# Masked dots in PSUM, and a sum of heads shared by POOL and PE, in the expert stage of a two-layer gated block

## The diff under test

The product of mask and dots goes to a PSUM tensor of two banks, `masked`, one head at a time, and `weigh` reads it from there; the exponential is written to `picked`, where before it replaced the grid. Scores beyond the 1024 experts are pushed down by 1e30 where they are below the eighth best, which makes their exponential zero, and one instruction multiplies them with the last dot for all four heads. POOL adds heads 0 and 1, and heads 2 and 3; PE adds the two sums as it transposes them, by accumulation in PSUM, and the fold of the last columns is done once for each of the two. Short results (the eights of best scores, the reciprocal deviation) go to PSUM too, and the transposes of a normalised tile stand one step earlier. Banks are dealt out anew; stage one changes in its banks alone. The diff is cut to its core, with less indentation:

```diff
-banks = [ctx.enter_context(nc.psum_tensor(f"bank{i}", [P, BANK], F32)) for i in (0, 1)]
+masked = ctx.enter_context(nc.psum_tensor("masked", [P, HID], F32))
         table_dots = ctx.enter_context(nc.psum_tensor("table_dots", [P, HID], F32))
-banks += [None, None]
+banks = [masked[:, 0:BANK], masked[:, BANK:HID], table_dots[:, 0:BANK], table_dots[:, BANK:HID]]
...
+simB, yB = banks[6], banks[7]
+x_top = masked[:, 0:HEADS * TOP].rearrange("p (h k) -> p h k", k=TOP)
+c_top = masked[:, HEADS * TOP:2 * HEADS * TOP].rearrange("p (h k) -> p h k", k=TOP)
+top = masked[:, 2 * HEADS * TOP:3 * HEADS * TOP].rearrange("p (h k) -> p h k", k=TOP)
+rstd_row = masked[:, 3 * HEADS * TOP:3 * HEADS * TOP + 1]
+below_top = masked[:, BANK:BANK + HEADS * PAIRS].rearrange("p (h k) -> p h k", k=PAIRS)
+least = sb("least", [P, 2, HEADS])
...
-def sum_pairs(s, q, pairs):
-    for h in pairs:
+def sum_heads(s, r):
+    for h in (0, 2):
         pool.wait_ge(b["act"], HEADS * s + h + 2)
-        pool.tensor_tensor(picked[:, q, h], picked[:, q, h], picked[:, q, h + 1], ALU.add)\
+        pool.tensor_tensor(picked[:, r, h], picked[:, r, h], picked[:, r, h + 1], ALU.add)\
             .then_inc(b["sum1"], 1)
-def sum_rest(s, q):
-    pool.wait_ge(b["sum1"], 2 * s + 2)
-    pool.tensor_tensor(picked[:, q, 0], picked[:, q, 0], picked[:, q, 2], ALU.add)\
-        .then_inc(b["sum2"], 1)
 def step_b(t, q, live):
     if 3 in live:
-        sum_pairs(t - 3, 1 - q, (0,))
+        sum_heads(t - 3, 1 - q)
     if 0 in live:
         ln_rstd(pool, q, t, b["ve"], b["rstd"])
-    if 3 in live:
-        sum_pairs(t - 3, 1 - q, (2,))
-        sum_rest(t - 3, 1 - q)
     if 1 in live:
         grids(t - 1, 1 - q)
...
 def pick(s, r, h):
     if h == 0:
         dve.wait_ge(b["dots"], s + 1)
-        wait(dve, b["st"], 2 * (s - 1))
+        dve.wait_ge(b["far"], s + 1)
+    else:
+        dve.wait_ge(b["zz"], HEADS * s + h)
     dve.wait_ge(b["grid"], HEADS * s + h + 1)
-    least = top[:, r, h, TOP - 1:TOP]
-    dve.scalar_tensor_tensor(out=picked[:, r, h, 0:HID], in0=grid[:, r, h, 0:HID], scalar=least,
+    dve.scalar_tensor_tensor(out=masked[:, :], in0=grid[:, r, h, 0:HID], scalar=least[:, r, h:h + 1],
                              in1=table_dots[:, :], op0=ALU.is_ge, op1=ALU.mult).then_inc(b["pick"], 1)
-    dve.scalar_tensor_tensor(out=picked[:, r, h, HID:GRID], in0=grid[:, r, h, HID:GRID], scalar=least,
-                             in1=table_dots[:, HID - 1:HID].to_broadcast([P, PAIRS]),
-                             op0=ALU.is_ge, op1=ALU.mult).then_inc(b["pick"], 1)
 def weigh(s, r, h):
     dve.wait_ge(b["ex"], HEADS * s + h + 1)
-    dve.tensor_tensor(picked[:, r, h], picked[:, r, h], grid[:, r, h], ALU.mult).then_inc(b["zz"], 1)
+    dve.wait_ge(b["pick"], (HEADS + 1) * s + h + 1 + (h == HEADS - 1))
+    dve.tensor_tensor(picked[:, r, h, 0:HID], masked[:, :], picked[:, r, h, 0:HID], ALU.mult)\
+       .then_inc(b["zz"], 1)
+def weigh_far(s, r):
+    dve.wait_ge(b["ex"], HEADS * (s + 1))
+    dve.tensor_tensor(picked[:, r, :, HID:GRID], picked[:, r, :, HID:GRID],
+                      table_dots[:, HID - 1:HID].unsqueeze(2).to_broadcast([P, HEADS, PAIRS]), ALU.mult)\
+       .then_inc(b["pick"], 1)
 def step_b(t, q, live):
     f, p, s, r = t - 1, t - 2, t - 3, 1 - q
     L, F, B1, B2, FIN = (k in live for k in range(5))
+    if B1:
+        pick(p, q, 0)
+        dve.wait_ge(b["e8"], p + 1)
+        dve.tensor_reduce(zsum[:, q], e8[:, q].rearrange("p (h k) -> p h k", k=TOP), AX.X, ALU.add)\
+           .then_inc(b["z"], 1)
+        weigh(p, q, 0)
     if FIN:
         dve.wait_ge(b["y"], t - 3)
-        dve.scalar_tensor_tensor(out=x_at(t - 4), in0=banks[6][:, 0:D], scalar=gate[:, 2:3],
+        dve.scalar_tensor_tensor(out=x_at(t - 4), in0=yB[:, 0:D], scalar=gate[:, 2:3],
                                  in1=x_at(t - 4), op0=ALU.mult, op1=ALU.add).then_inc(b["x"], 1)
     if L:
         dve.wait_ge(a["x"], t + 1)
         ln_stats(dve, x_at(t), q, t + T, b["ve"])
     if B1:
-        pick(p, q, 0)
-        dve.wait_ge(b["e8"], p + 1)
-        dve.tensor_reduce(zsum[:, q], e8[:, q].rearrange("p (h k) -> p h k", k=TOP), AX.X, ALU.add)\
-           .then_inc(b["z"], 1)
         pick(p, q, 1)
         dve.wait_ge(b["z"], p + 1)
         dve.reciprocal(rz[:, q], zsum[:, q]).then_inc(b["rz"], 1)
+        weigh(p, q, 1)
+    if B2:
+        for h in (0, 2):
+            dve.wait_ge(b["sum1"], 2 * s + h // 2 + 1)
+            dve.tensor_reduce(picked[:, r, h, HID - 1:HID], picked[:, r, h, HID - 1:GRID], AX.X, ALU.add)\
+               .then_inc(b["last"], 1)
+    if B1:
         pick(p, q, 2)
+        weigh_far(p, q)
+        weigh(p, q, 2)
         pick(p, q, 3)
+        weigh(p, q, 3)
+    if L:
+        if isinstance(t, int) and t == 0:
+            dve.wait_ge(a["tqs"], T)
+        if B1:
+            dve.wait_ge(b["zz"], HEADS * (p + 1))
+        dve.wait_ge(b["rstd"], t + 1)
+        dve.tensor_copy(rstd_row, rstd[:, q:q + 1]).then_inc(b["row"], 1)
+    if F:
+        if B1 and not L:
+            dve.wait_ge(b["zz"], HEADS * (p + 1))
+        held(dve, b["simS"], f + 1)
+        for h in range(HEADS):
+            first, second = h * NK, BANK // 2 + h * NK
+            dve.max(x_top[:, h], simS[:, r, first:first + NK])
+            dve.max(top_y[:, r, h], simS[:, r, second:second + NK])
+            last = dve.max(c_top[:, h], simS[:, r, first + NX:first + NK])
+        last.then_inc(b["mx"], 1)
     if L:
         if isinstance(t, int) and t < 2:
             dve.wait_ge(a["xT"], T)
         wait(dve, b["xT"], t - 1)
-        ln_apply(dve, xn[:, q], x_at(t), q, t, b["rstd"], b["xn"])
-    if B1:
-        weigh(p, q, 0)
-    if B2:
-        dve.wait_ge(b["sum2"], s + 1)
-        dve.tensor_reduce(tail[:, r:r + 1], picked[:, r, 0, HID - 1:GRID], AX.X, ALU.add)\
-           .then_inc(b["tail"], 1)
-    if B1:
-        weigh(p, q, 1)
-    if B2:
-        dve.wait_ge(b["tail"], s + 1)
-        dve.tensor_copy(picked[:, r, 0, HID - 1:HID], tail[:, r:r + 1]).then_inc(b["last"], 1)
-    if F:
-        held(dve, b["simS"], f + 1)
-        for h in range(HEADS):
-            first, second = h * NK, BANK // 2 + h * NK
-            dve.max(top_x[:, r, h], simS[:, r, first:first + NK])
-            dve.max(top_y[:, r, h], simS[:, r, second:second + NK])
-            last = dve.max(top_c[:, r, h], simS[:, r, first + NX:first + NK])
-        last.then_inc(b["mx"], 1)
-    if B1:
-        weigh(p, q, 2)
+        dve.wait_ge(b["row"], t + 1)
+        dve.scalar_tensor_tensor(out=xn[:, q], in0=x_at(t), scalar=mv[:, q, 0:1],
+                                 in1=rstd_row.to_broadcast([P, D]), op0=ALU.subtract, op1=ALU.mult)\
+           .then_inc(b["xn"], 1)
     if F:
         dve.wait_ge(b["mx"], f + 1)
-        wait(dve, b["ex"], HEADS * (f - 1))
         y = top_y[:, r].unsqueeze(2).to_broadcast([P, HEADS, TOP, TOP])
         dve.tensor_tensor(cand[:, r].rearrange("p h (i j) -> p h i j", j=TOP),
-                          top_x[:, r].unsqueeze(3).to_broadcast([P, HEADS, TOP, TOP]), y, ALU.add)\
+                          x_top.unsqueeze(3).to_broadcast([P, HEADS, TOP, TOP]), y, ALU.add)\
            .then_inc(b["cand"], 1)
+        wait(dve, b["ex"], HEADS * (f - 1))
         dve.tensor_tensor(grid[:, r, :, HID:GRID].rearrange("p h (i j) -> p h i j", j=TOP),
-                          top_c[:, r].unsqueeze(3).to_broadcast([P, HEADS, TOP, TOP]), y, ALU.add)\
-           .then_inc(b["cand"], 1)
-        held(dve, b["cand"], 2 * f + 2)
+                          c_top.unsqueeze(3).to_broadcast([P, HEADS, TOP, TOP]), y, ALU.add)\
+           .then_inc(b["edge"], 1)
+        held(dve, b["cand"], f + 1)
         for h in range(HEADS):
-            last = dve.max(top[:, r, h], cand[:, r, h])
+            last = dve.max(top[:, h], cand[:, r, h])
         last.then_inc(b["t8"], 1)
-    if B1:
-        weigh(p, q, 3)
-    if F:
         dve.wait_ge(b["t8"], f + 1)
-        dve.tensor_scalar(nm[:, r], top[:, r, :, 0], -1.0, None, ALU.mult).then_inc(b["nm"], 1)
+        dve.tensor_scalar(nm[:, r], top[:, :, 0], -1.0, None, ALU.mult).then_inc(b["nm"], 1)
+        dve.tensor_copy(least[:, r], top[:, :, TOP - 1]).then_inc(b["least"], 1)
+        dve.wait_ge(b["edge"], f + 1)
+        dve.tensor_tensor(below_top, grid[:, r, :, HID:GRID],
+                          top[:, :, TOP - 1:TOP].to_broadcast([P, HEADS, PAIRS]), ALU.is_lt)\
+           .then_inc(b["below"], 1)
+        dve.wait_ge(b["nm"], f + 1)
         wait(dve, b["e8"], f - 1)
-        dve.tensor_tensor(d8[:, r].rearrange("p (h k) -> p h k", k=TOP), top[:, r],
-                          top[:, r, :, 0:1].to_broadcast([P, HEADS, TOP]), ALU.subtract).then_inc(b["d8"], 1)
+        dve.tensor_tensor(d8[:, r].rearrange("p (h k) -> p h k", k=TOP), top,
+                          nm[:, r].unsqueeze(2).to_broadcast([P, HEADS, TOP]), ALU.add).then_inc(b["d8"], 1)
+        dve.wait_ge(b["below"], f + 1)
```

(140 more changed lines are left out.)

5 lines of the change are left out of this document (removed).

## The program it belongs to

```python
# hidden_states: tokens x 256; keys: 4 heads x 64 keys x 2 x 64
q = jnp.einsum('btd,ed->bte', hidden_states, W_q)
q = q.reshape(b, t, 2, h, n).transpose(2, 0, 1, 3, 4)
sim = jnp.einsum('pbthn,hkpn->pbthk', q, keys)
scores_xy, idx_xy = jax.lax.top_k(sim, K)        # K = 8, for each of the two halves
sx, sy = (scores_xy[0], scores_xy[1])
ix, iy = (idx_xy[0], idx_xy[1])
all_scores = (sx[..., :, None] + sy[..., None, :]).reshape(b, t, h, K * K)
all_idx = (ix[..., :, None] * nk + iy[..., None, :]).reshape(b, t, h, K * K)   # nk = 64
scores, pk = jax.lax.top_k(all_scores, K)
indices = jnp.take_along_axis(all_idx, pk, axis=-1)
de = down_embed[indices]      # 1024 experts: a larger index gives the last one
ue = up_embed[indices]
w = jax.nn.silu(jnp.einsum('btd,bthkd->bthk', hidden_states, de) * jax.nn.softmax(scores, axis=-1))
experts_states = jnp.einsum('bthk,bthkd->btd', w, ue)
dense = jnp.einsum('bti,di->btd', jax.nn.silu(jnp.einsum('btd,id->bti', hidden_states, W_up)), W_down)
return dense + experts_states
```

## Baseline

| | before |
|---|---|
| time, median of 3 | 798.25 us (796.39 to 801.81) |
| span of the profiled execution | 796.8 us |
| PE busy | 666.5 us, 84% |
| VectorE (DVE) busy | 599.3 us, 75% |
| POOL busy | 472.1 us, 59% |
| ScalarE (ACT) busy | 388.6 us, 49% |
| mean granted TensorE clock | 0.900 |

### Profiler output for the unedited kernel

One profiled execution on the slowest core, in us unless ns is written; L12 is line 12 of the kernel. 1 busy time (PEld: TensorE's weight loads), 2 busy tenths in 40 slices (PEclk: granted clock), 3 DMA queues, 4 the chain that ended last, 5 costly groups with the idle time before them and its releaser, 6 DMA issues.

```text
span 796.8 us, 13109 instructions
## 1 busy us (share of the span) xinstructions
PE 666.5 (84%) x3588; PEld 546.7 (69%) x3589; DVE 599.3 (75%) x1435; ACT 388.6 (49%) x750; POOL 472.1 (59%) x428
## 2 busy tenths in 40 slices
PE   6898397988777887777886799999835999999994
PEld 5785174676555676555675678888625899999993
DVE  3786999999999999999999358899854455545540
ACT  3442575765666765666766445555510333223321
POOL 2114678766787666787677416777621555566551
PEclk9999789988889988889989799999955999999998
DMA  6522000000000000000000065656020111111120
GB/s 235 198 76 67 0 1 0 1 1 1 0 0 0 0 0 0 0 0 0 0 1 0 1 232 185 197 171 225 22 69 13 38 52 54 55 52 47 46 48 8
DMA packets 19729, 41.73 MB, mean 52 GB/s; under 512 B 4014, under 2 KB 12207, under 8 KB 19057
## 3 DMA queue, kind: packets, MB, share of 16 engines
q1 hardware_dynamic: 14400, 26.24, 10.2%
q0 software_dynamic: 3312, 8.13, 3.7%
q10 hardware_dynamic: 1984, 6.98, 2.5%
HBM read 37.14 MB, written 5.11 MB: 53 GB/s over the span
## 4 chain that ended last, share of the span: by engine, by line
PE 49%; DVE 28%; issue 13%; DMA 5%; POOL 2%; ACT 1%; DVEq 1%; SPq 0%; POOLq 0%; ACTq 0%
PE bank L1294 8%; DVE region L592 7%; DVE region L584 7%; PE bank L1160 6%; PE bank L1104 5%; PE table_dots L1280 4%; DMA region<-tokens,index_in 4%; DVE xn L347 3%; PE bank L1280 3%; PE bank L1153 3%; PE bank L1212 2%; PE bank L1043 2%; PE bank L1214 2%; DVE region L586 2%; PE bank L1194 2%
## 5 line engine op out<-in xcount | busy, mean ns | idle before, releaser
L431 POOL TENSOR_TENSOR region<-region 128x1024 f32<-128x1024 f32 x64 | 153.9, 2434 | 10.0 <-ACT region L928 10.0
L592 DVE TENSOR_TENSOR region<-region 128x1088 f32<-128x1088 f32 x64 | 156.8, 2452 | 0.0
L352 POOL TENSOR_TENSOR rstd<-ve,neg_half 128x1 f32<-128x1 f32 x71 | 39.3, 554 | 166.8 <-DVE ve L343 166.8
L901 ACT ACTIVATE region<-region,rz 128x1088 f32<-128x1088 f32 x64 | 75.2, 1201 | 64.4 <-DVE region L592 64.4
L440 POOL TENSOR_TENSOR region<-region 128x1088 f32<-128x1088 f32 x32 | 81.4, 2546 | 30.9 <-ACT region L901 30.9
L1294 PE MATMUL bank<-region 128*128 x368 | 83.4, 380 | 0.8 <-DVE region L822 0.8
L1104 PE MATMUL bank<-region 128*128 128x256 f32 x256 | 82.0, 479 | 0.8 <-DVE xs L600 0.8
L584 DVE SCALAR_TENSOR_TENSOR region<-region,table_dots 128x1024 f32<-128x1024 f32 x64 | 81.3, 1271 | 1.0 <-issue 0.8
L1153 PE MATMUL bank<-ident,region 128*128 128x128 f32 x128 | 28.2, 393 | 56.6 <-DVE region L630 56.6
L1294 PEld LDWEIGHTS bank<-region 128*128 128x128 f32 x368 | 68.1, 190 | 9.5 <-issue 1.2
L1104 PEld LDWEIGHTS bank<-region 128*128 128x128 f32 x256 | 61.9, 250 | 18.0 <-issue 6.7
(11 more groups left out here) (197 smaller groups left out, 1476.0 us busy)
## 6 DMA issues: line engine op xcount, KB each, us to landing
region<-in_w SPq DMA_DIRECT2D x32, 512.0 KB, 4.8
ctxb<-in_ctxT SPq DMA_DIRECT2D x32, 128.0 KB, 2.1
xs<-in_x SPq DMA_DIRECT2D x16, 128.0 KB, 2.3
tokens<-xs SPq DMA_DIRECT2D x16, 128.0 KB, 4.4
region<-in_demb ACTq DMA_DIRECT2D x1, 1024.0 KB, 4.9
region<-in_wup ACTq DMA_DIRECT2D x1, 1024.0 KB, 4.7
region<-in_wdn ACTq DMA_DIRECT2D x1, 1024.0 KB, 5.5
region<-in_uemb ACTq DMA_DIRECT2D x1, 1024.0 KB, 4.8
```

What stands on the lines that cost most here:

```text
L431: pool.tensor_tensor(grid[:, r, h, 0:HID].rearrange("p (a b) -> p a b", b=NK), simS[:, r, h * NK:h * NK + NX].unsqueeze(2).to_broadcast([P ...
L592: dve.tensor_tensor(picked[:, r, h], picked[:, r, h], grid[:, r, h], ALU.mult).then_inc(b["zz"], 1)
L901: act.activation(picked[:, q, h], picked[:, q, h], ACT.Silu, scale=rz[:, q, h:h + 1])\
```

## A guess before measuring

PE was taken to set the pace: 19.8 us plus 1.97 for transposes, less up to 1.7, plus order costs, gives 21.2 us per tile. Saving 2.7 us over some 16 tiles gives 753 us, 8 in 10 between 737 and 774.

## Measured

Change in run time: -11.4%.

The kernel takes 708.79 us (median of 4, 705.68 to 710.32) against 797.5 us before; the ratio is 0.8861 (95% interval 0.8835 to 0.8887). The profiled execution of after took 705.68 us, with a span of 704.0 us (before: 796.8). The first update of xs in stage two comes at 117.20 us (before 123.65), the last at 370.19 us (before 463.33): 86.7 of the 92.8 us between the two spans lie there, 6.5 us ahead of it, and what comes behind it takes the same time as before (333.8 and 333.5 us).

What follows compares the result with a forecast made beforehand.

Steps and rivals of the forecast that it cites:

- VectorE's own time: Stage two, VectorE: both passes near 1.27 us, 5.5 us less per tile, VectorE falling to some 17 us per tile.
- The step that failed: Stage two, PE's work per tile: 19.8 us busy at clock 0.86, 21.8 us with eight more transposes at 1.97 us.
- the 1.7 us of the dense half: Stage two, PE: its 4 us wait for summed heads vanishes, giving up to 1.7 us back per tile at full clock.
- the 1.1 us for order: Stage two, per tile: cost of order, semaphores and shared banks, taking 20.1 us to 21.2 us.
- What I took for the reason: Product with the exponentials: both operands in SBUF while POOL works there cost an extra 1.4 us; masked dots in PSUM avoid it.
- The sum shared by POOL and PE: Stage two: POOL loses one of seven additions of 2.4 to 2.5 us; PE gets eight more transposes, 1.97 us.
- The slower side: Stage two: stall stays, mask-product turns leave PE idle at low clock; tile 24.5 us, 808 us; slower by over 1%: 0.03.

## Looking back

### Why the prediction was right in direction and wrong in size

I forecast 753 us from a tile of 21.2 us; measured were 708.79 us and a tile of 17.6 us.

**VectorE's own time was right.** I expected the product with the exponentials near 1.27 us instead of 2.65 and VectorE near 17 us per tile; measured were 1.22 us and 15.8 us. Nothing in the kernel after has two large operands in SBUF on VectorE, and POOL's grids, which I had left as they were, became quicker too, 1.90 instead of 2.44 us each.

**The step that failed is the size of PE's work.** I took it from PE's busy time, 19.8 us per tile at a mean granted clock of 0.86, added 1.97 us for eight transposes, gave 1.7 us back for the clock, and put 1.1 us on top for order and waits: 21.2 us. From start to start, at full clock and without a pause, the work takes 17.60 us, and 16.73 us without the eight new transposes, as the kernel after took per tile with those left out.

What I misread is the clock. In the kernel before, PE pauses 3.96 us in each tile, and behind the pause its granted clock is 0.50, half of full speed: in one tile from 281.03 to 286.10 us. Eight transposes (1.76 us from start to start) and half of the dense product (3.3 us) run there; at a clock of 1.00, in the kernel after, sixteen transposes took 1.75 us and that half 1.7. I gave back the 1.7 us of the dense half and took the transposes at the halved clock for their price. So the busy time was 3.1 us too long (1.6 for the dense half, 0.9 for the old transposes, some 0.6 for modelled ends), where I gave back 1.7; the new transposes cost 0.87 us, not 1.97; and the 1.1 us for order wasn't needed, since PE has no pause at all. That is 1.4 + 1.1 + 1.1 = 3.6 us per tile.

**What I took for the reason was only a part.** I put nearly all of VectorE's gain on the PSUM operand. With the masked dots alone moved back to SBUF the kernel took 721.6 us, 13 us more, and its product 1679 ns, not 2645; with the normalised tile read from SBUF as well 723.6 us. VectorE's busy time rose by 1.9 us per tile, which the time shows only in part, since PE needs 17.6 us anyway. The larger part of the stall had gone by the order: in the kernel before, the normalised tile and two products stand behind each other while POOL builds its grids, and these two and the fourth took 2.85 to 3.3 us each (the third 1.5). With the order of masks and products alone changed there, their mean fell from 2645 to 1739 ns, VectorE's busy time per tile from 22.1 to about 19 us, and the kernel from 798.5 to 770.1 us.

**The main cause of the measured outcome is the new order of PE's work, on top of VectorE's shorter time.** With PE's order alone put back in the kernel after, it took 770.0 us: 61 of the 89 us are gone, though VectorE's instructions are as short as in the kernel after. A tile takes 20.65 us and later about 22, and PE pauses 2.8 us in each. The reason is a ring of waits: the last mask frees the PSUM tensor for the next dots, the transposes stand behind the dots on PE, ScalarE's copies behind the transposes, its exponentials behind those, and the products and masks of the next tile wait for the exponentials. In the kernel after, the transposes and the whole dense product stand ahead of the dots, and the ring is open. VectorE's shorter time is needed too: with POOL and VectorE in each other's way again (masked dots in SBUF, third addition on POOL) it took 738.4 us, with POOL as the pace.

The ring of the kernel before was another one. Its dots weren't late (they waited 0.26 us); its transposes waited for VectorE's copy of the last column, behind four masks, the normalised tile and two products, and the update of xs, which begins the masks of the next tile, waited for PE's up product behind the transposes. With VectorE's order changed there (770.1 us), PE waited 3.5 us per tile for the last mask and VectorE over 2 us for PE. The numbers don't add up to 89, and shouldn't: each undoes a different link. PE's new order wasn't tried alone in the kernel before, where its transposes need other banks. Nor was it tried to undo alone what the change does to ScalarE, whose exponentials no longer wait for the masks, or the earlier transposes of the normalised tile. How the rest of the 89 us divides is open.

**The sum shared by POOL and PE** counted in my sum as 2.5 us less on POOL and up to 2 us more on PE. With it undone in the kernel after, the time is 700.0 us, 9 us less, because PE is the limit. In the kernel before the same part alone gave 18 us (781.0 us), but hardly for POOL's sake: VectorE's busy time per tile fell by less than 0.4 us. The folds came ahead of the second product, so that PE no longer waited for them (2.8 instead of 34.2 us in nine tiles), and with that VectorE's 1.3 us per tile for PE went. It is a gain on the way and a loss at the end.

**The clock** was mostly a result. With PE kept busy in the kernel before, the granted clock was 1.00 instead of 0.86, and the time 788.9 us, 10 us less; with PE's old order in the kernel after, the lower clock made up about 9 of the 61 us.

**The slower side** that I named needed a product that stays stalled and a PE that pauses. PE's pauses alone, with its old order put back, gave 770.0 us, and the stall of the products alone 721.6 us; neither came near 808. The two weren't put back together.

### What to carry to other kernels

Before forecasting that a second engine becomes the limit, measure its work from start to start in a stretch without pauses; busy time with a part at half the clock, and with modelled ends, made 16.7 us look like 19.8. Look up the granted clock of the very rows from which a price is taken: eight transposes seemed to cost 1.97 us and cost 0.87. Look for the ring that closes over several engines when the first limit is removed, and ask what stands ahead of the instruction that waits latest: in-order work that doesn't need that wait belongs in front of it. Judge a stall by the engine's busy time per tile, not by the mean of one group, since a stall can move to another instruction. When a change has several parts, try its parts again at the end, since one that paid while another engine was the limit can cost later.

### What the runs showed of the hardware

VectorE and POOL take turns on instructions that both read SBUF: a product of 1.22 us took 3.51 us when it started 0.06 us behind an addition of 2.49 us, while masks with one PSUM operand stayed between 1.25 and 1.29 us. The Trainium skill says in "SBUF — State Buffer", section "Who interferes with whom", that a VectorE instruction with two SBUF inputs contends with a GpSimd instruction that reads SBUF, and that one with at most one SBUF input doesn't, unless it runs in a mode that takes both port pairs. The traces agree with both. They don't quite bear out turns of whole instructions: where POOL was the pace, the lengths of both engines' instructions added up to 20.5 us per tile, and a tile took 18.98.

I hadn't expected that it hits the smallest instructions as hard: a tensor_scalar on 128 x 4 elements, 157 ns in the kernel before, took 1863 ns on the mean where the interleaved order had moved it beside POOL's work. It has one SBUF input; the Trainium skill, in "SBUF — State Buffer", section "Who interferes with whom", names tensor_scalar among the forms that can enter modes with both port pairs. Nor that so much can be hidden: the same products with the same operands took 2645 ns on the mean in the old order and 1739 ns with masks between them.

PE's granted clock fell after pauses, and not after every one. In the kernel before, the 5 us behind a pause of 3.96 us had a clock of 0.50, and the 3.5 us behind them 1.00. In the kernel after with PE's old order, the same pause of 2.78 us per tile left the mean clock at 1.00 from 150 to 250 us and at 0.93 from 250 to 300 us: the same eight matmuls for the dots took 3.70 us in one tile and 5.40 us in the next.
